# Products of unused result on TensorE in the combine-and-route stage, and routing batches of 18, 16, 12 and 4 tiles

### What is the reference?

```python
xn = layernorm(x)
x = x + gnn(xn, edge_attr_16, edge_attr_4, ...) + mix(xn)   # attention over edges; linear attention over nodes
x = x + ffn(layernorm(x), router_w, w1, w2, w3)             # 8 experts, each node goes to its best 2

def ffn(flat):
    probs = softmax(flat @ router_w.T)
    top_probs, top_idx = top_k(probs, 2)                    # gates: the two, divided by their sum
    h = silu(einsum('nc,ehc->neh', flat, w1)) * einsum('nc,ehc->neh', flat, w3)
    return einsum('ne,nec->nc', gates, einsum('neh,ech->nec', h, w2))
```

### What does the change do?

`zeros` (128 x 512, f32) is handed to the stage. TensorE gets more matmuls, all into the PSUM tile `p_total`, whose real result is written after them: four of 128 x 512 before the first tile, one of 128 x 256 after each tile's transposes, five of 128 x 512 ahead of each batch's wait for its choice of experts. The batches become 18, 16, 12 and 4 tiles.

```diff
-def combine_and_route(nc, x, xnT_d, agg_d, mix, bias_parts, ones_33, router, ident, eps_col, sent_d, tab, turns_i, out):
+def combine_and_route(nc, x, xnT_d, agg_d, mix, bias_parts, ones_33, router, ident, eps_col, zeros, sent_d, tab, turns_i, out):
...
-    BATCHES = ((0, 16), (16, 30), (30, 42), (42, NT))
+    BATCHES = ((0, 18), (18, 34), (34, 46), (46, NT))
...
+            def idle_products(n):
+                for _ in range(n):
+                    pe.matmul(p_total[:, :], zeros[:, 0:P], zeros[:, :], start=True, stop=True)
+
+            idle_products(4)
             pe.wait_ge(rw_in, 16)
             pe.wait_ge(counted, CONSTANTS)
             attention_part(0)
@@
                 turn_nodes(t)
                 if t == NT - 1:
                     expert_logits(t)
+                pe.matmul(p_total[:, 0:DIM], ident[:, :], mix[:, 0, :], start=True, stop=True)
                 k = batch_due(t)
                 if k is not None:
                     w = BATCHES[k][1] - BATCHES[k][0]
+                    idle_products(5)
                     pe.wait_ge(chosen_ok, k + 1)
```

More of the change, by code:

```diff
@@ L1300, in feed_forward @@
         turns_i = outer.enter_context(nc.sbuf_tensor("turns", [1, 2], I32))
-        combine_and_route(nc, x, xnT_d, agg_d, mix, bias_parts, ones_33, router, ident, eps_col, sent_d, tab, turns_i, out)
+        combine_and_route(nc, x, xnT_d, agg_d, mix, bias_parts, ones_33, router, ident, eps_col, zeros, sent_d, tab, turns_i, out)
         experts(nc, sent_d, tab, turns_i, w1T, w3T, w2T, ident, zeros, out)
-def combine_and_route(nc, x, xnT_d, agg_d, mix, bias_parts, ones_33, router, ident, eps_col, sent_d, tab, turns_i, out):
+def combine_and_route(nc, x, xnT_d, agg_d, mix, bias_parts, ones_33, router, ident, eps_col, zeros, sent_d, tab, turns_i, out):
     E, B = EXPERTS, 3
-    BATCHES = ((0, 16), (16, 30), (30, 42), (42, NT))
+    BATCHES = ((0, 18), (18, 34), (34, 46), (46, NT))
     MOST = max(t1 - t0 for t0, t1 in BATCHES)
```

### What does the profiler show before the change?

How to read it: one execution, slowest core, us unless ns; L and a number is a source line. 1 busy time by engine, 2 the same in 40 slices (tenths; PEclk the granted TensorE clock), 3 DMA queues, 4 the chain that set the end, 5 groups by cost and what they waited for, 6 DMA issues and landing times. The chain is left out here.

```text
span 2201.1 us, 46042 instructions
## 1 busy us (share of the span) xinstructions
PE 1942.8 (88%) x12102; PEld 1652.7 (75%) x12102; DVE 1657.7 (75%) x4281; ACT 1119.7 (51%) x2433; POOL 1120.4 (51%) x1150
## 2 busy tenths in 40 slices
PE   5739999999999999999897888189999999999996
PEld 4537777777777777777675666089999999999996
DVE  4758898999999999999884665256666666666665
ACT  4534454544545444454433444156666666666664
POOL 3557777777777777777750255412222222222222
PEclk8968999999999999999996555589999999999998
DMA  6686666666666666666553565577777677777775
GB/s 198 202 285 171 168 173 163 173 174 169 173 169 169 170 175 171 170 169 172 161 141 101 160 201 181 154 194 191 188 191 187 185 191 187 191 190 189 191 187 145
DMA packets 259479, 391.82 MB, mean 178 GB/s; under 512 B 48936, under 2 KB 197440, under 8 KB 259288
## 3 DMA queue, kind: packets, MB, share of 16 engines
q1 hardware_dynamic: 191016, 234.79, 34.6%
q0 software_dynamic: 61984, 149.58, 29.6%
q10 hardware_dynamic: 6416, 6.76, 0.9%
HBM read 319.62 MB, written 73.02 MB: 178 GB/s over the span
## 5 line engine op out<-in xcount | busy, mean ns | idle before, releaser
L406 POOL DMA_INDIRECT edge_G<-node_table,edge_idx x784 | 754.5, 962 | 245.2 <-issue 232.6
L1753 POOL DMA_INDIRECT out_x<-ffn_y,ffn_tags x108 | 199.4, 1847 | 582.6 <-ACT ffn_y L1863 555.6
L1000 PE MATMUL edge_O<-edge_G,edge_oh 128*128 128x264 f32 x1568 | 389.8, 402 | 1.5 <-DVE edge_G L631 1.5
L1000 PEld LDWEIGHTS edge_O<-edge_G,edge_oh 128*128 128x128 f32 x1568 | 296.2, 195 | 50.9 <-DVE edge_G L631 1.6
L1766 DVE TENSOR_TENSOR ffn_w_low<-ffn_w_whole,ffn_w_high 128x1368 fp32r<-128x1368 f32 x165 | 265.6, 1636 | 26.5 <-ACT ffn_w_high L1849 26.5
L1849 ACT ACTIVATE ffn_w_high<-ffn_w_whole 128x1368 fp32r<-128x1368 f32 x165 | 228.4, 1384 | 7.1 <-DMA ffn_w_whole<-in_w2T 4.9
L631 DVE TENSOR_TENSOR edge_G<-edge_G,edge_W 128x1792 f32<-128x1792 f32 x112 | 225.3, 2012 | 0.2 <-ACT edge_W L810 0.2
L969 PEld LDWEIGHTS edge_RB<-edge_erw,edge_oht 128*128 128x128 f32 x1582 | 200.0, 200 | 12.1 <-issue 6.9
L969 PE MATMUL edge_RB<-edge_erw,edge_oht 128*128 128x32 f32 x1582 | 195.8, 278 | 4.9 <-DMA edge_erw<-right_scores 4.9
L1881 ACT ACTIVATE ffn_h_high<-ffn_h 114x512 fp32r<-114x512 f32 x162 | 102.4, 632 | 191.2 <-DVE ffn_h L1795 191.2
L1798 DVE TENSOR_TENSOR ffn_h_low<-ffn_h,ffn_h_high 114x512 fp32r<-114x512 f32 x162 | 112.1, 692 | 113.2 <-ACT ffn_h_high L1881 113.2
(11 more groups left out here) (317 smaller groups left out, 5589.3 us busy)
## 6 DMA issues: line engine op xcount, KB each, us to landing
ffn_w_whole<-in_w1T SPq DMA_DIRECT2D x56, 684.0 KB, 4.9
ffn_w_whole<-in_w3T SPq DMA_DIRECT2D x56, 684.0 KB, 6.3
ffn_w_whole<-in_w2T SPq DMA_DIRECT2D x56, 684.0 KB
edge_dstb<-in_dst_cols SPq DMA_DIRECT2D x115, 196.0 KB, 3.8
aggregate<-edge_osum SPq DMA_DIRECT2D x112, 132.0 KB
ffn_xr<-rows_by_expert SPq DMA_DIRECT2D x56, 258.0 KB, 2.8
edge_G<-node_table,edge_idx POOLq DMA_INDIRECT x784
node_table<-edge_G POOLq DMA_DIRECT2D x50, 144.0 KB, 2.3
```

What stands on the lines that cost most here:

```text
L406: pool.indirect_dma_start(G[:, b, t, :], None, table, bass.IndirectOffsetOnAxis(idx[:, half, b, t:t + 1], 0)).then_inc(gathered[b], 16)
L1000: pe.matmul(pO[c][:, 0:AGG], oh[:, c, t, :], G[:, b, t, 0:AGG], start=(t == 0), stop=(t == ET - 1))
L1753: pool.indirect_dma_start(out, bass.IndirectOffsetOnAxis(tags[:, b, tt, 0:1].bitcast(I32), 0), y[:, b, tt, :], None, bounds_check=NODES - ...
```

### What were the times without the change?

| | |
|---|---|
| time, median of 3 runs | 2210.27 us (2193.47 to 2210.78) |
| profiled execution: its own time | 2202.85 us |
| profiled execution: span | 2201.1 us |
| TensorE busy | 1942.8 us (88%) |
| VectorE busy | 1657.7 us (75%) |
| ScalarE busy | 1119.7 us (51%) |
| GpSimd busy | 1120.4 us (51%) |
| mean granted clock of TensorE | 0.909 |

### What was expected?

TensorE at half clock was taken to pace the stage, with GpSimd's scatters limiting what reaches its end. A gain near 50 us less some 8 for DMA, about 42 net, gave 2168 us, 8 times in 10 between 2145 and 2207.

### What happened to the run time?

The edit saved 1.5% of the run time.

| | before | after |
|---|---|---|
| median | 2210.53 us (2193.47 to 2216.76, 4 runs) | 2174.36 us (2172.45 to 2175.22, 4 runs) |
| span of the profiled execution | 2201.1 us | 2173.5 us |
| mean granted clock of TensorE | 0.909 | 0.951 |

The ratio is 0.9846, 95% interval 0.9824 to 0.9867: the kernel became faster by 1.5%, or some 34 us. Among 19 later runs of the kernel before, the one fastest by far (2196.47 us) has the highest mean clock, 0.920; the others lie between 0.902 and 0.914. Its trace was not kept, so where its clock was up is not shown.

A forecast was written before the change was run, and what follows sets the result against it.

The forecast's parts named there:

- The clock would rise and stay for most of the stage: Combine-and-route stage: added products lift TensorE's granted clock from 0.50 to full for most of it; low clock costs up to 76 us.
- A tile costs about 2.5 us: Stage's tile loop: 2.16 us plus about 0.4 for the added product, partly in idle time; 60 us saved over 50 tiles.
- the sum: Stage's end: 20 tiles of 2.5 us, some 9 us routing, then 127 us of scatters; end near 1360 instead of 1410.
- Not all of it reaches the end: End of the stage: GpSimd's 100 scatters of 1.27 us need 127 us after the first batch is routed.
- A gain near 50 us: End of the stage: the last scatter ends near 1360 us instead of 1410.
- an allowance of 8 for the DMA engines: Tile loads on top of scatters ask more of the DMA engines; some 8 us taken off the gain, about 42 net.
- without large gaps: GpSimd's scatters: the smaller last batch lets them run without large gaps.
- The shorter last batch would be worth 10 us: Last batch of the stage: 10 us taken off the about 40 us growth in the forecast's slower case.
- the rival's sum: Stage at half clock: grows by about 40 us less 10, about 2240 us; slower by over 1% given 0.11.
- The way to the other side: Tile loop: added work too little to hold the clock, 4.6 us a tile, about 2240 us; slower by over 1%: 0.11.

### Why was the prediction right, and where its size came from?

The main cause of the measured 1.5% (0.9846 of the time before) is TensorE's granted clock in the combine-and-route stage. Before, it stood at 0.50, the lower of the two levels (1.2 and 2.4 GHz), and one tile followed the other by 3.69 us; after, it stands at 1.00 for long stretches, and the step is 2.47 us. The stage shrank from 241.9 to 205.6 us. Of the two parts of the change, the products do it all: with them alone, and the old batches, the kernel ran at 0.9845 of the time before; with the new batches alone at 1.0015 (0.999 to 1.004).

- **The clock would rise and stay for most of the stage.** Right. What keeps it up is the one small product in each tile: with it and the new batches, and no burst, the ratio was 0.9843, and the clock came up from 0.50 within the loop after a few tiles of 4.54 us. With the bursts alone the clock came up at each burst, fell again within two windows of 4 us, and the ratio was 1.003. The products over the routing waits were to carry the clock across them. That failed in part: with everything in place it was at 0.50 from 1296 to 1308 us, behind the second wait.
- **A tile costs about 2.5 us.** The figure is right, 2.47, but partly by luck. The 2.16 us that the sum starts from was no whole tile: it was read in the start-up of the stage, from a step without the products for the router logits, in which TensorE was busy for only 1.61 us. Nor did the added product fall into idle time: over 17 tiles at full clock TensorE counts as busy for 42.10 of 42.10 us. At half clock the product costs 4.54 less 3.69, or 0.85 us; halved, that is some 0.43 us at full clock, which leaves about 2.05 us for the tile without it (both are estimates; no run has such tiles in a row). The two errors roughly cancelled.
- **Not all of it reaches the end, because GpSimd's 100 scatters take 127 us after the first batch.** Right as a mechanism: the scatters took 128 to 129 us in all six kernels, and the stage ends when they end.
- **A gain near 50 us before an allowance of 8 for the DMA engines: 42 net.** Here the size was off: the ratio gives 34 us, and the stage in the trace became 36.2 us shorter. Three terms are mis-sized.
  - The first scatter was put 63.4 us into the stage (1232 less 1168.6) and came at 68.3, 4.9 us late. The routing of the 18 tiles took 11.9 us from VectorE's first step to the first scatter (1232.37 to 1244.22), not 9; the first tile began 5.9 us into the stage, behind the four added products, not 4.4; the tiles took 50.6 us, not 50.
  - GpSimd was to go "without large gaps"; it waited 9.3 us in all for the later batches, for which the sum had nothing. The tiles stand still while a batch is routed: the two steps across the first routing took 17.0 us (1232.11 to 1249.12) in place of 4.9, and the second batch's slots came 4.87 us after GpSimd was through with the first's scatters.
  - The 8 us taken off for loads that contend with scatters show neither in the pace of the tiles nor in that of the scatters. With the scatters running beside them, at 271 GB/s, 13 tiles took 32.22 us, 2.48 each; without scatters, at 173 GB/s, 17 tiles took 42.10 us, 2.48 each. The scatters took 128.0 us, against 128.6 before.

  With 1 us more for the scatters than the 127 of the sum, 4.9 and 9.3 make 15.2 us of lost gain. That the 8 us covered half of it is luck.
- **The shorter last batch would be worth 10 us.** This stood in the rival's sum, and it is wrong. Without the added products the new batches made the stage 6.5 us longer (248.3 against 241.9); with them, 0.8 us shorter (205.6 against 206.4). Four tiles less in the last batch means that the third is ready four tiles later; GpSimd still has scatters of the third to do when the last batch arrives (it then waits 0.30 us, no more than between any two scatters). A larger first batch also delays the first scatter: by 9 us at half clock, by 4.7 at full clock, where it gave back as much in shorter waits.
- **The way to the other side: the added work is too little to hold the clock, at 4.6 us a tile.** The price was right (4.54 us), the condition did not come about for more than about four tiles at a time.

The Trainium skill, on the page "TensorE: Matmul & The Clock Gate", section "Part 1: The HAM clock gate", says that the throttled clock is the default and activity releases it. The trace agrees: 0.50 in the first 4 us of the stage (1176 to 1180) and 0.93 in the next four, towards the end of the burst of products and behind it. In the section "HAM oscillation — how this bites in real kernels" the same page blames idle gaps between groups of matmuls for a clock that falls back. In this case that isn't the whole of it: before, the profile counts TensorE busy for 4.00 of every 4.00 us from 1184 to 1240 us, and the clock stayed at 0.50 all the while. What in the tiles' own work leaves it there, and how large a product it takes, no run here shows.

### What carries over to other kernels?

Where TensorE paces a stage of many small steps and the granted clock there is 0.50, a product of unused result in each step can pay for itself: here it cost 0.85 us a tile at half clock (4.54 against 3.69) and bought a step of 2.47 us. Put it inside the loop, not in bursts between its parts. Then look for the engine that ends the stage: here GpSimd's scatters took the same 128 us whatever the clock, so 1.2 us a tile, 61 us over 50 tiles, became 36. Moving tiles from the last batch to the first three gained nothing beyond 1 us: a first batch of two tiles more starts the scatters later, and that uses up what is saved in the waits behind it. And when the price of a step is read from a trace, read it from a step that holds all of the loop's work.

### What was not expected of the hardware?

- "Busy" does not tell at which clock TensorE will run. At 3.69 us a tile without the added product it was busy 4.00 of 4.00 us and stayed at 0.50 up to the first routing wait (15 tiles, 55 us from 1182.91); at 4.54 us a tile with the product it was equally "busy" and came up to 1.00 after about four tiles at the start of the stage, and after up to three behind the routing waits.
- A full clock got by a burst was gone within two 4 us windows under the tiles' own work, although the same work plus one 128 x 256 product in each tile held it for 18 tiles on end.
